# A gated linear attention block with a low-rank feed-forward layer: front by halves, other orders of products, and a second block by pairs

## The chip, the cores and the metric

The kernel runs on eight cores of one Trainium2 chip. Each core computes 512 of the 4 x 1024 tokens, with the 512 tokens ahead of its own as a prefix (cores that hold the first half of a sequence treat a prefix of zeros, so all run the same program). The metric is the device time of the slowest core, in us. The spans and rows come from one profiled execution of the same program.

## The reference

With D = 256, keys 256 and values 512 wide, four heads, chunks of 64 tokens, and a feed-forward layer of 1024 through a rank of 64:

```python
def _L0_attn_ref(x, Wq, Wk, Wv, Wg, gk_w1, gk_w2, gk_b2, g_norm_w, Wo):
    q, k, v = x @ Wq, x @ Wk, x @ Wv
    gk = log_sigmoid(x @ gk_w1 @ gk_w2 + gk_b2) / 16.0
    def step(Hst, inp):                      # per chunk, bi = cumsum of gk in it
        qg, kg = qi * exp(bi) * scale, ki * exp(-bi)
        o = einsum(qg, Hst) + einsum(einsum(qg, kg) * causal, vi)
        Hst = exp(b_last) * Hst + einsum(ki * exp(b_last - bi), vi)
    o = o / rms(o) * g_norm_w                # per head
    g = x @ Wg
    return (o * g * sigmoid(g)) @ Wo
def _L0_ffn_ref(x, U1, V1, b1, U2, V2, b2):
    return (gelu(x @ U1 @ V1 + b1) @ U2) @ V2 + b2
x = x + _L0_attn_ref(_layernorm(x), ...)
x = x + _L0_ffn_ref(_layernorm(x), ...)
```

## The kernel before

Each engine has a program written out by hand, and semaphores hand work from one to the next; an engine takes its instructions in the order of its program. `OWN` and `PRE` are the core's own 512 tokens and the prefix; a tile is 128 tokens, four to a group. Weights and activations that go through the fast matmul are split into a high part (a rounded copy, by ScalarE or VectorE) and a remainder (by VectorE or GpSimd), and a product is the sum of high x high, rest x high and high x rest.

**Front.** SyncE issues most loads (L226 on), ScalarE two (L327). VectorE takes the moments of each token tile (`norm_moments`, L472), GpSimd the reciprocal root (`norm_scale`, L267), and VectorE scales the prefix tiles (`norm`, L487); own tiles are scaled by ScalarE (L338) after VectorE's `norm_shift` (L480). Before the tokens are there, TensorE multiplies zeros (`warm_up`, L925). It transposes the tokens (`transpose_tokens`, L698) into banks of PSUM; ScalarE copies them out as `xT_hi` (`take_xT`, L331), VectorE takes the remainder `xT_lo` (`rest_xT`, L493). From the transposed tokens come keys (`project_T_*`, "wk") and the gate's low rank (`gate_low`, L708, 16 wide, tiled to 128 rows). ScalarE copies the low rank (`take_low`, L343), VectorE its remainder, `gate_z` (L720) multiplies by `w2` (tiled to 128 rows by the host in `small`, split, and one piece moved by a small transfer, `w2_again`, L401), and ScalarE takes softplus (`soft_gates`, L347), two of 512 columns per group.

**Middle.** VectorE sums the gates up (`scan_after`, `scan_cum`); ScalarE takes exponentials. The prefix keys times their decay (`kh`, L541) are transposed to tokens (`to_tokens`, L770), split again (`kh_tok`), and multiplied with the prefix tokens (`prefix_xk`, L778); `border_state` (L792) makes the state at the border from that and `wv`. Own queries, values (`project`, L762, one tile of 128 tokens in a bank; `take_values`, L353, copies it out on ScalarE) and gates follow. There are eight banks, and the value tiles use two in turn.

**Attention and output.** `scores` (L802), VectorE's mask (`probs`, L590), `attend_tile` (probs x values), `key_values`, the states (`next_states`, L600), `attend_state` (queries x states). ScalarE squares, GpSimd takes the root, VectorE gates (`gated`, L610). The gated tiles are transposed (`transpose_y`) and multiplied by `wo`: tiles 0 and 1 as split products (`output_high`, `output_low`), 2 and 3 as plain 32-bit ones (`output`, L866). VectorE adds the residual, takes moments and scales (`second_moments`, `second_norm`).

**Second block.** Per tile TensorE transposes, `first_rank` (L881) multiplies by `u1`; per pair of tiles, `hidden` (L895) fills four banks of 512 with `v1` (split in two, the bias as further rows), ScalarE takes GELU (`gelu`, L386), `contract` (L909) and `finish` (L920) follow, with tokens stored at the end. An order of `hidden`, `contract` and the transposes of the next pair is written out at the end of TensorE's program.

## Time and profile before

| | before |
|---|---|
| median of three runs, us | 82.17 (81.94 to 82.67) |
| profiled execution: span of the slowest core (2), us | 80.2 |
| spans of the other cores, us | 79.2 to 80.1 |
| TensorE matmul busy, us | 71.0 (89%) |
| TensorE weight load busy, us | 59.6 (74%) |
| VectorE, us | 46.6 (58%) |
| ScalarE, us | 39.4 (49%) |
| GpSimd, us | 34.5 (43%) |
| read from HBM, MB | 4.75 |

The span runs from the first to the last instruction of a core; the time contains it and what lies around it. TensorE's share is high all through, but it is an average, and a matmul that multiplies zeros counts as busy; so each stretch is read by itself. In the rows, PE is TensorE, PEld its weight load, ACT ScalarE, DVE VectorE, POOL GpSimd, SP SyncE. L12 is line 12 of the kernel. A time in brackets is how long the engine stood idle ahead of the row, and what ended it.

### The profile page before, as it was taken

How to read it: one execution, taken by the hardware profiler on the slowest of the kernel's cores; microseconds unless marked ns; L12 is line 12 of the kernel's file. 1: busy time of each engine (PE TensorE's matmuls, PEld its weight loads, DVE VectorE, ACT ScalarE, POOL GpSimd, SP SyncE). 2: the span in 40 equal slices, each digit the busy share in tenths (PEclk: the TensorE clock that was granted, in tenths of full speed). 3: DMA queues.
4: the chain of work that ended last, by engine and by line, in shares of the span. 5: the costliest groups of instructions: out<-in, count | busy, mean ns of one | idle time of the engine just before them, and what ended most of it. 6: DMA issues, size and time to landing. Idle time of an engine off the chain costs nothing.

```text
span 80.2 us, 1395 instructions; the slowest of 8 cores (79.2 to 80.2 us)
## 1 busy us (share of the span) xinstructions
PE 71.0 (89%) x504; PEld 59.6 (74%) x504; DVE 46.6 (58%) x121; ACT 39.4 (49%) x95; POOL 34.5 (43%) x54
## 2 busy tenths in 40 slices
PE   4999569799999994869999999999999897999950
PEld 4999438588888882569799998788996886678620
DVE  0142579339950899892059995097996895250370
ACT  1533142967579648890450003998528337529000
POOL 5543146860069803996960000688038708200000
DMA  0969999999400000000000000000000000000033
GB/s 7 288 96 160 225 370 331 329 283 196 109 0 0 0 4 0 0 4 0 12 0 0 0 0 0 0 0 0 8 0 0 0 0 0 8 0 0 0 129 133
DMA packets 3159, 5.40 MB, mean 67 GB/s; under 512 B 368, under 2 KB 1936, under 8 KB 3152
## 3 DMA queue, kind: packets, MB, share of 16 engines
q1 hardware_dynamic: 2816, 4.85, 22.0%
q10 hardware_dynamic: 336, 0.46, 2.3%
q8 instruction: 4, 0.07, 0.4%
q14 instruction: 3, 0.02, 0.1%
HBM read 4.75 MB, written 0.52 MB: 66 GB/s over the span
## 4 chain that ended last, share of the span: by engine, by line
PE 52%; DVE 20%; DMA 8%; ACT 8%; issue 3%; POOL 3%; SPq 2%; POOLq 1%; DVEq 0%
DMA x_pre<-x_pre_dram 8%; PE bank L737 6%; PE bank L830 5%; PE bank L915 5%; PE bank L788 4%; PE bank L694 4%; PE bank L696 3%; PE bank L695 3%; PE bank L840 3%; PE bank L716 3%; DVE xn_own L637 3%; PE bank L806 2%; PE bank L923 2%; PE bank L885 2%; DVE cum L516 2%
## 5 line engine op out<-in xcount | busy, mean ns | idle before, releaser
L928 PE MATMUL bank<-zeros 128*128 128x128 f32 x66 | 9.2, 306 | 1.1 <-POOL zeros L245 1.1
L928 PEld LDWEIGHTS bank<-zeros 128*128 128x128 f32 x66 | 8.9, 221 | 1.1 <-POOL zeros L245 1.1
L368 ACT ACTIVATE sq<-bank 128x128 f32<-128x128 f32 x16 | 4.2, 293 | 8.4 <-PE bank L840 8.3
L619 DVE SCALAR_TENSOR_TENSOR gate<-bank,rrms,gate 128x128 f32<-128x128 f32 x16 | 4.5, 344 | 3.3 <-POOL rrms L313 2.7
L475 DVE BATCH_NORM_STATS2 stats_pre<-x_pre 128x6 f32<-128x256 f32 x4 | 1.7, 427 | 7.4 <-DMA x_pre<-x_pre_dram 7.4
L597 DVE COPY_PREDICATED probs<-causal,bank 128x512 f32<-128x512 uint32 x4 | 2.7, 726 | 4.6 <-PE bank L806 4.6
L264 POOL TENSOR_TENSOR wg_lo<-wg,wg_hi 128x1024 fp32r<-128x1024 f32 x1 | 3.4, 3436 | 3.6 <-DVE wg_hi L470 3.6
L264 POOL TENSOR_TENSOR wv_lo<-wv,wv_hi 128x1024 fp32r<-128x1024 f32 x1 | 2.6, 2618 | 5.3 <-ACT wv_hi L394 5.3
L311 POOL TENSOR_TENSOR meansq<-ssq,eps_sum 128x4 f32<-128x4 f32 x4 | 0.8, 204 | 9.4 <-ACT sq L368 9.4
L694 PE MATMUL bank<-wv_hi,xT_own_hi 128*128 128x512 f32 x8 | 3.3, 414 | 1.3 <-ACT vals L355 1.3
L359 ACT ACTIVATE gate<-bank 128x512 f32<-128x512 f32 x4 | 2.5, 624 | 3.5 <-PE bank L696 3.5
L905 PE MATMUL bank<-lowT_own,v_hi 128*128 128x256 f32 x16 | 4.2, 298 | 0.0
L313 POOL TENSOR_TENSOR rrms<-meansq,neg_half 128x4 f32<-128x4 f32 x4 | 4.0, 1010 | 0.3
L870 PE MATMUL bank<-wo,wg 128*128 128x256 f32 x16 | 4.1, 380 | 0.0
L830 PE MATMUL bank<-vals,probs 128*128 128x128 f32 x32 | 4.1, 281 | 0.0
L830 PEld LDWEIGHTS bank<-vals,probs 128*128 128x128 f32 x32 | 3.7, 191 | 0.3 <-issue 0.3
L906 PE MATMUL bank<-lowT_pre,v_lo 128*128 128x256 f32 x16 | 3.9, 281 | 0.0
L318 POOL TENSOR_TENSOR var<-mv,eps 128x1 f32<-128x1 f32 x4 | 0.9, 225 | 6.5 <-DVE mv L633 6.5
L368 ACT ACTIVATION_READ_ACCUMULATOR sq<-bank 128x1 f32 x16 | 3.6, 225 | 0.0
L905 PEld LDWEIGHTS bank<-lowT_own,v_hi 128*128 128x128 f32 x16 | 3.0, 189 | 0.7 <-DVE lowT_own L644 0.7
L694 PE MATMUL bank<-wg_hi,xT_own_hi 128*128 128x512 f32 x8 | 3.4, 430 | 0.0
L637 DVE TENSOR_SCALAR xn_own<-x_own,mv,rstd 128x256 f32<-128x256 f32 x4 | 2.4, 610 | 1.7 <-POOL rstd L320 1.6
(176 smaller groups left out, 205.9 us busy)
## 6 DMA issues: line engine op xcount, KB each, us to landing
x_pre<-x_pre_dram SPq DMA_DIRECT2D x4, 128.0 KB, 4.7
x_own<-x_own_dram SPq DMA_DIRECT2D x2, 256.0 KB, 8.2
wv<-wv_dram SPq DMA_DIRECT2D x1, 512.0 KB, 9.2
wg<-wg_dram SPq DMA_DIRECT2D x1, 512.0 KB, 9.0
wo<-wo_dram SPq DMA_DIRECT2D x1, 512.0 KB, 9.8
v<-v_dram SPq DMA_DIRECT2D x1, 512.0 KB, 11.6
out<-x_pre SPq DMA_DIRECT2D x4, 128.0 KB, 2.1
wq<-wq_dram ACTq DMA_DIRECT2D x1, 256.0 KB, 6.1
```

Of the source, the lines that this page charges most:

```text
L264: pool.tensor_tensor(flat(split[name][1][:, :, :]), flat(raw[name][:, :, :]), flat(split[name][0][:, :, :]).bitcast(F32), ALU.subtract).th ...
L313: pool.tensor_tensor(rrms[:, j, :], meansq[:, j, :], neg_half[:, :], ALU.pow).then_inc(rrms_done, 1)
L368: s = act.activation(sq[:, hh, e], banks[SCORE_BANK[pair][hh]][:, e], ACT.Square, accum_out=ssq[:, j, 2 * m + hh:2 * m + hh + 1])
L619: yj = dve.scalar_tensor_tensor(out=y[:, j, e], in0=banks[SCORE_BANK[pair][hh]][:, i * dv:(i + 1) * dv], scalar=rrms[:, j, 2 * m + hh:2 * ...
L637: dve.tensor_scalar(x2n[:, j, :], x2[:, j, :], mv2[:, j, 0:1], rstd2[:, j:j + 1], ALU.subtract, ALU.mult).then_inc(x2n_done, 1)
L694: mm(dst, left[0], right[0], start=first, stop=False)
L737: s = mm(banks[bank[m]][:, :], split[name][w][:, k, m * P:(m + 1) * P], xT_p[g][t][:, k, :], start=(w == t == k == 0), stop=(w == 1 and k ...
L830: s = mm(banks[SCORE_BANK[pair][hh]][:, i * dv:(i + 1) * dv], probs[:, hh, i, :], vals[:, j, h * dv:(h + 1) * dv], start=(i == 0), stop=Fa ...
L870: s = mm(banks[PROJ_BANK[j]][:, 0:D], yT[j][:, h * P:(h + 1) * P], raw["wo"][:, h, :], start=(h == 0), stop=(h == HEADS - 1))
L905: mm(h, split["v1"][0][:, 2 * b + i, :], pT[:, t], start=True, stop=False)
L915: s = mm(banks[LOW2_BANK[pair]][hh * RF:(hh + 1) * RF, 0:PT], u2[:, fc, :], hT[pair][:, fc, :], start=(b == 0), stop=(b == 3))
L928: mm(banks[WARM_BANK][:, 0:P], zeros[:, :], zeros[:, :], start=True, stop=True)
```

## The change

**Loads.** SyncE's order becomes prefix tiles 0 and 1, wk, prefix tiles 2 and 3, the own tokens, wv, wq, wg, wo, and the second block's weights; wq moves to it from ScalarE's queue, where a plain 16 x 256 w2 stands behind the constants instead. The bias b1 becomes a column of the constants, so its load and its rows of v1 go. **Front.** TensorE itself copies w2 to eight groups of 16 rows, by a product with a repeated identity (`spread_w2`); ScalarE and VectorE split the result, and `w2_again` goes. Of 28 + 5 warm-ups 12 + 12 + 3 are left, with the spread between. Transposes, high and rest products and `gate_low` take 256 tokens at a time. **Middle.** wv's high part is copied ahead of the prefix's softplus; values stand ahead of queries, with four banks for four tiles; wq's parts come later. **Attention and output.** The masked scores have a buffer for each pair; states and their products move up; output tiles 2 and 3 are split products too. **Second block.** First rank and hidden products take a pair of tiles in two blocks of 64 rows, in plain 32 bits; GELU takes 256 columns and the bias.

Loads, GpSimd, ScalarE, VectorE and the new helpers (the order of VectorE and ScalarE in the front is shown by rows further down):

```diff
-            load_tokens(PRE, x_pre)
...
+            load_prefix(0)
+            load_prefix(1)
             load("wk", raw["wk"][:, :, :], wk_d)
-            load_tokens(OWN, x_own)
+            load_prefix(2)
+            load_prefix(3)
+            load_own(0)
+            load_own(1)
             load("wv", raw["wv"][:, :, :], wv_d)
+            load("wq", raw["wq"][:, :, :], wq_d)
             load("wg", raw["wg"][:, :, :], wg_d)
             load("wo", raw["wo"][:, :, :], wo_d)
+            load("u1", u1[:, :, :], u1_d)
             load("v1", v1[:, :, :], v1_d)
...
+            norm_scale(PRE, (0, 1), 1)
+            norm_scale(PRE, (2,), 2)
+            norm_scale(PRE, (3,), 3)
             weight_lo("wk")
+            norm_scale(OWN, (0, 1), 1)
+            norm_scale(OWN, (2, 3), 2)
+            weight_lo("wv")
             weight_lo("wq")
-            pool.wait_ge(after_done, MC)
-            weight_lo("wv")
+            pool.memset(probs[:, 1, :, :, :], 0.0).then_inc(probs_zero, 1)
...
-            def gelu(pair, bs):
-                for b in bs:
-                    act.wait_ge(h_ps, 4 * pair + b + 1)
-                    act.activation(flat(hT[pair][:, 2 * b:2 * b + 2, :]), banks[H_BANK[b]][:, :], ACT.Gelu_apprx_tanh).then_inc(gelu_done, 1)
+            def gelu(pair, fcs):
+                for fc in fcs:
+                    act.wait_ge(h_ps, FC * pair + (fc // 4 + 1) * 4)
+                    both = H_BANK[fc // 4]
+                    act.activation(hT[pair][:, fc, :].rearrange("p (a t) -> p a t", a=2), bank[:, both:both + 2, (fc % 4) * P:(fc % 4 + 1) * P],
+                                   ACT.Gelu_apprx_tanh, bias=b1[:, fc:fc + 1]).then_inc(gelu_done, 1)
...
-            act.activation(w2_split[:, :], w2, ACT.Copy).then_inc(w2_hi, 1)
             act.activation(neg_bias[:, :], gate_bias, ACT.Copy, scale=-1.0).then_inc(neg_done, 1)
-            act.wait_ge(w2_lo, 1)
-            act.dma_start(w2_split[3 * LOW:4 * LOW, :].bitcast(F32), w2_split[LOW:2 * LOW, :].bitcast(F32)).then_inc(w2_again, 16)
-            weight_hi("wq")
+            act.wait_ge(w2_ps, 1)
+            act.activation(w2_split[0:3 * LOW, :], banks[W2_BANK][0:3 * LOW, 0:DK], ACT.Copy).then_inc(w2_hi, 1)
...
             take_values(0)
+            take_values(1)
...
-            take_values(1)
-            for b in range(2):
-                act.wait_ge(kh_tok_ps, b + 1)
-                act.activation(flat(kh_tok[0][:, 2 * b:2 * b + 2, :]), banks[KH_TOK_BANK[b]][:, :], ACT.Copy).then_inc(kh_tok_hi, 1)
-            take_values(2)
-            take_values(3)
+                act.wait_ge(kh_tok_ps, m + 1)
+                act.activation(flat(kh_tok[0][:, 2 * m:2 * m + 2, :]), banks[KH_TOK_BANK[m]][:, :], ACT.Copy).then_inc(kh_tok_hi, 1)
+                take_values(2 + m)
...
+            dve.memset(w2_split[3 * LOW:4 * LOW, :].bitcast(F32), 0.0).then_inc(w2_zero, 1)
+            dve.wait_ge(consts, 1)
+            dve.tensor_copy(spread[:, :, :], ident[0:R, 0:R].unsqueeze(1).to_broadcast([R, P // R, R])).then_inc(spread_done, 1)
...
+            def first_low(pair):
+                dve.wait_ge(p_ps, pair + 1)
+                dve.tensor_copy(pT[:, pair, :], banks[P_BANK[pair]][:, 0:P]).then_inc(pT_done, 1)
...
+            def spread_w2():
+                pe.wait_ge(in_of["w2"], 16)
+                pe.wait_ge(spread_done, 1)
+                mm(banks[W2_BANK][:, 0:DK], spread[:, :, :].rearrange("p a b -> p (a b)"), w2[:, :], start=True, stop=True).then_inc(w2_ps, 1)
...
+            def first_rank(pair):
+                pe.wait_ge(x2nT_done, 2 * pair + 2)
                 for k in range(KC):
-                    s = mm(banks[P_BANK[j]][:, 0:P], u1[:, k, :], x2nT[:, k, j * P:(j + 1) * P], start=(k == 0), stop=(k == KC - 1))
+                    for i in range(2):
+                        j = 2 * pair + i
+                        s = mm(banks[P_BANK[pair]][i * RF:(i + 1) * RF, 0:P], u1[:, k, :], x2nT[:, k, j * P:(j + 1) * P],
+                               start=(k == 0), stop=(k == KC - 1))
...
+            def hidden(pair, fcs):
+                pe.wait_ge(pT_done, pair + 1)
+                for fc in fcs:
+                    if pair > 0 and fc % 4 == 0:
+                        pe.wait_ge(gelu_done, fc + 4)
+                    for i in range(2):
+                        r = slice(i * RF, (i + 1) * RF)
+                        s = mm(banks[H_BANK[fc // 4] + i][:, (fc % 4) * P:(fc % 4 + 1) * P], v1[r, fc, :], pT[r, pair, :], start=True, stop=True)
+                    s.then_inc(h_ps, 1)
```

TensorE's order:

```diff
             pe.wait_ge(zeros_done, 1)
-            warm_up(20)
+            warm_up(12)
             pe.wait_ge(consts, 2)
-            warm_up(8)
-            transpose_tokens(PRE)
-            warm_up(5)
-            project_T_high("wk", PRE, KPRE_BANK)
-            gate_low(PRE)
-            project_T_rest("wk", PRE, KPRE_BANK)
-            transpose_tokens(OWN)
-            pe.wait_ge(w2_again, 16)
+            spread_w2()
+            warm_up(12)
+            transpose_tokens(PRE, 0)
+            warm_up(3)
+            project_T_high("wk", PRE, KPRE_BANK, 0)
+            gate_low(PRE, 0)
+            project_T_rest("wk", PRE, KPRE_BANK, 0)
+            transpose_tokens(PRE, 1)
+            project_T_high("wk", PRE, KPRE_BANK, 1)
+            gate_low(PRE, 1)
+            project_T_rest("wk", PRE, KPRE_BANK, 1)
+            transpose_tokens(OWN, 0)
+            transpose_tokens(OWN, 1)
+            project_T_low("wk", PRE, KPRE_BANK, kpre_ps)
             gate_z(PRE)
-            project_T_low("wk", PRE, KPRE_BANK, kpre_ps)
-            project_T_high("wk", OWN, K_BANK)
-            gate_low(OWN)
-            project_T_rest("wk", OWN, K_BANK)
+            pe.wait_ge(xT_lo[OWN], 1)
+            project_T_high("wk", OWN, K_BANK, 0)
+            project_T_high("wk", OWN, K_BANK, 1)
+            gate_low(OWN, 0)
+            gate_low(OWN, 1)
+            project_T_rest("wk", OWN, K_BANK, 0)
+            project_T_rest("wk", OWN, K_BANK, 1)
             project_T_low("wk", OWN, K_BANK, k_ps)
             pe.wait_ge(soft_done[PRE], MC)
             gate_z(OWN)
-            project_T("wq", OWN, Q_BANK, q_ps)
-            for j in (0, 1):
-                pe.wait_ge(soft_done[OWN], j + 1)
-                project("wv", j, V_BANK[j], v_ps)
+            project("wv", 0, V_BANK[0], v_ps)
+            project("wv", 1, V_BANK[1], v_ps)
+            pe.wait_ge(soft_done[OWN], 1)
+            project("wv", 2, V_BANK[2], v_ps)
             pe.wait_ge(kh_done, MC)
             for b in range(2):
                 to_tokens(lambda m, j: tile(kh, m, j), KH_TOK_BANK[b], (2 * b, 2 * b + 1), kh_tok_ps)
-            for j in (2, 3):
-                pe.wait_ge(v_done, j - 1)
-                project("wv", j, V_BANK[j], v_ps)
-            pe.wait_ge(v_done, NT)
+            pe.wait_ge(soft_done[OWN], 2)
+            project("wv", 3, V_BANK[3], v_ps)
+            pe.wait_ge(v_done, 2)
+            project_T_high("wq", OWN, Q_BANK, 0)
+            project_T_high("wq", OWN, Q_BANK, 1)
+            project_T_rest("wq", OWN, Q_BANK, 0)
+            project_T_rest("wq", OWN, Q_BANK, 1)
+            project_T_low("wq", OWN, Q_BANK, q_ps)
+            pe.wait_ge(v_done, 3)
             prefix_xk()
+            pe.wait_ge(v_done, 4)
             project("wg", 0, G_BANK[0], g_ps)
             pe.wait_ge(kg_done, MC)
...
             scores(0)
             scores(1)
             border_state()
-            attend_tile(0)
             key_values()
-            attend_tile(1)
-            attend_state(0)
+            pe.wait_ge(state_done, 1)
             project("wg", 1, G_BANK[1], g_ps)
-            attend_state(1)
+            attend_tile(0, True)
+            attend_state(0, False)
+            attend_state(1, True)
+            attend_tile(1, False)
             pe.wait_ge(gate_done, 1)
...
             output_high(0)
-            transpose_y(2)
             output_low(0)
             output_high(1)
+            transpose_y(2)
             output_low(1)
             transpose_y(3)
-            output(2, range(HEADS))
+            output_high(2)
+            output_low(2)
             transpose_x2n(0)
-            output(3, (0,))
             transpose_x2n(1)
+            output_high(3)
             first_rank(0)
-            output(3, (1,))
+            output_low(3)
+            hidden(0, range(FC))
+            transpose_x2n(2)
+            contract(0, (0, 1))
+            transpose_x2n(3)
+            contract(0, (2,))
             first_rank(1)
-            output(3, (2, 3))
-            hidden(0, (0, 1))
-            transpose_x2n(2)
-            hidden(0, (2, 3))
-            first_rank(2)
-            transpose_x2n(3)
-            contract(0, (0, 1))
-            first_rank(3)
-            contract(0, (2, 3))
-            hidden(1, range(4))
+            contract(0, (3,))
+            hidden(1, range(FC))
             contract(1, range(4))
             finish(0)
```

VectorE in the front, before: the prefix is `xn_pre` (scaled) and `xT_pre_lo` (remainder), the own moments are BN_STATS and BN_AGGR.

```order
L490 TENSOR_SCALAR xn_pre<-x_pre,mv_pre,rstd_pre 128x256
L523 TENSOR_TENSOR w_split<-pack,w_split 128x8x16 [waits w1_hi]
L490 TENSOR_SCALAR xn_pre<-x_pre,mv_pre,rstd_pre 128x256 [waits rstd_done_pre]
L490 TENSOR_SCALAR xn_pre<-x_pre,mv_pre,rstd_pre 128x256
L475 BN_STATS stats_own<-x_own 128x6 [waits x_in_own0] x2
L478 BN_AGGR mv_own<-stats_own 128x2 [waits stats_done_own] x2
L475 BN_STATS stats_own<-x_own 128x6 [waits x_in_own1] x2
L478 BN_AGGR mv_own<-stats_own 128x2 [waits stats_done_own] x2
L498 TENSOR_TENSOR xT_pre_lo<-bank,xT_pre_hi 128x2x256 [waits xT_hi_pre]
L484 SCALAR_TENSOR_TENSOR shift<-mv_own,rstd_own 128x2 [waits rstd_done_own]
L498 TENSOR_TENSOR xT_pre_lo<-bank,xT_pre_hi 128x2x256 [waits xT_hi_pre]
```

After the change, from the scaling of the first prefix tiles:

```order
L477 TENSOR_SCALAR xn_pre<-x_pre,mv_pre,rstd_pre 128x256
L462 BN_STATS stats_pre<-x_pre 128x6 [waits x_in_pre2]
L465 BN_AGGR mv_pre<-stats_pre 128x2 [waits stats_done_pre]
L462 BN_STATS stats_pre<-x_pre 128x6 [waits x_in_pre3]
L465 BN_AGGR mv_pre<-stats_pre 128x2 [waits stats_done_pre]
L485 TENSOR_TENSOR xT_pre_lo<-bank,xT_pre_hi 128x2x256 [waits xT_hi_pre]
L477 TENSOR_SCALAR xn_pre<-x_pre,mv_pre,rstd_pre 128x256 [waits rstd_done_pre] x2
L462 BN_STATS stats_own<-x_own 128x6 [waits x_in_own0] x2
L465 BN_AGGR mv_own<-stats_own 128x2 [waits stats_done_own] x2
L462 BN_STATS stats_own<-x_own 128x6 [waits x_in_own1] x2
L465 BN_AGGR mv_own<-stats_own 128x2 [waits stats_done_own] x2
L485 TENSOR_TENSOR xT_pre_lo<-bank,xT_pre_hi 128x2x256 [waits xT_hi_pre]
```

The first remainder now stands ahead of the second scaling and of the own moments, the moments of prefix tiles 2 and 3 behind the scaling of tiles 0 and 1, and the second remainder behind the own moments.

ScalarE from the copy of the prefix's low rank on, before (`soft` is softplus; `e_after`, `enb` and `eb` are exponentials):

```order
L345 ACTIVATE lowT_pre<-bank 128x512 [waits low_ps_pre]
L336 ACTIVATE xT_own_hi<-bank 128x2x256 [waits xT_ps_own] x2
L351 ACTIVATE soft<-bank,neg_bias 128x512 [waits z_ps_pre,neg_done]
L351 ACTIVATE soft<-bank,neg_bias 128x512 [waits z_ps_pre]
L345 ACTIVATE lowT_own<-bank 128x512 [waits low_ps_own]
L394 ACTIVATE wv_hi<-wv 128x1024 [waits in_wv]
L351 ACTIVATE soft<-bank,neg_bias 128x512 [waits z_ps_own] x2
```

And after:

```order
L341 ACTIVATE lowT_pre<-bank 128x512 [waits low_ps_pre]
L332 ACTIVATE xT_own_hi<-bank 128x2x256 [waits xT_ps_own] x2
L387 ACTIVATE wv_hi<-wv 128x1024 [waits in_wv]
L347 ACTIVATE soft<-bank,neg_bias 128x512 [waits z_ps_pre,neg_done]
L347 ACTIVATE soft<-bank,neg_bias 128x512 [waits z_ps_pre]
L341 ACTIVATE lowT_own<-bank 128x512 [waits low_ps_own]
L387 ACTIVATE wq_hi<-wq 128x512 [waits in_wq]
L347 ACTIVATE soft<-bank,neg_bias 128x512 [waits z_ps_own] x2
```

The copy `wv_hi` moves from between the low rank and the second softplus to ahead of the first; `wq_hi` comes to its old place.

TensorE from the last value tile (L694 to L696) to the prefix product (L788), before; the queries (L737, wq) stand ahead of all values there, and the third value tile and the transposes of the decayed prefix keys ahead of these rows:

```order
L696 MATMUL bank<-wv_hi,xT_own_lo 128x512
L694 MATMUL bank<-wv_hi,xT_own_hi 128x512 [waits lo_wv,hi_wv,v_done]
L695 MATMUL bank<-wv_lo,xT_own_hi 128x512
L696 MATMUL bank<-wv_hi,xT_own_lo 128x512
L694 MATMUL bank<-wv_hi,xT_own_hi 128x512
L695 MATMUL bank<-wv_lo,xT_own_hi 128x512
L696 MATMUL bank<-wv_hi,xT_own_lo 128x512
L788 MATMUL bank<-kh_tok_hi,xn_pre_hi 128x256 [waits xn_lo,kh_tok_hi,xn_hi,v_done]
L788 MATMUL bank<-kh_tok_hi,xn_pre_hi 128x256
L788 MATMUL bank<-kh_tok_hi,xn_pre_hi 128x256 [waits kh_tok_hi]
```

And after, from the last product of the last value tile (L674) over the queries (L719, wq) to the prefix product (L765):

```order
L674 MATMUL bank<-wv_hi,xT_own_lo 128x512
L719 MATMUL bank<-xT_own_hi,wq_hi 128x256 [waits xT_hi_own,hi_wq,v_done]
L719 MATMUL bank<-xT_own_hi,wq_hi 128x256 x3
L719 MATMUL bank<-xT_own_hi,wq_hi 128x256 [waits xT_hi_own,hi_wq]
L719 MATMUL bank<-xT_own_hi,wq_hi 128x256 x3
L719 MATMUL bank<-xT_own_lo,wq_hi 128x256 [waits xT_lo_own]
L719 MATMUL bank<-xT_own_lo,wq_hi 128x256 x3
L719 MATMUL bank<-xT_own_lo,wq_hi 128x256 [waits xT_lo_own]
L719 MATMUL bank<-xT_own_lo,wq_hi 128x256 x3
L719 MATMUL bank<-xT_own_hi,wq_lo 128x512 [waits lo_wq]
L719 MATMUL bank<-xT_own_hi,wq_lo 128x512 x3
L765 MATMUL bank<-kh_tok_hi,xn_pre_hi 128x256 [waits xn_lo,kh_tok_hi,xn_hi,v_done]
```

All queries now stand between the last value tile and the prefix product. The third and the fourth value tile no longer wait for an emptied bank (`v_done`); that wait stands at the queries, for the first two tiles, and at the prefix product, for the third.

## Rows read from the trace of the kernel before

**Rows 1.** Spans per core, with the mean granted clock
```profile
core 2: 80.2 us, clock 1.000
```

**Rows 2.** Chain of waits in order of time, core 2: start us, us, what
```profile
2.17 6.72 DMA x_pre<-x_pre_dram
...
16.01 0.91 PE bank L737 x4
```

**Rows 3.** Timeline, TensorE, cores 1, 1, 1, 2: start us, us, instruction [idle before]
```profile
1.06 9.36 PE L928 MATMUL bank<-zeros 128*128 128x128 f32 x56 [1.06 <-POOL zeros L245]
10.25 1.23 PE L704 MATMUL bank<-ident,xn_pre 128*128 128x128 f32 x8
11.32 1.28 PE L928 MATMUL bank<-zeros 128*128 128x128 f32 x10
...
1.06 7.91 PE L928 MATMUL bank<-zeros 128*128 128x128 f32 x56 [1.06 <-POOL zeros L245]
```

**Rows 4.** Warm-ups' line, core 1: ns min/median/max, start; window 6 to 7: busy (records)
```profile
L928 PE MATMUL bank<-zeros x66: 275/275/581, 1.1 to 12.3; 128*128 128x128 f32 x66
...
6.00:7.00 1.00, 1.00 (x7) 1.00 (x7) 1.00 0.79 79
```

**Rows 5.** Timeline, core 1, ScalarE
```profile
10.89 1.22 ACT L336 ACTIVATE xT_pre_hi<-bank 128x512 fp32r<-128x512 f32 x2 [0.53 <-PE bank L704]
13.63 2.08 ACT L341 ACTIVATE xn_own<-x_own,shift,rstd_own 128x256 f32<-128x256 f32 x4 [1.52 <-DVE shift L484]
15.62 0.58 ACT L345 ACTIVATE lowT_pre<-bank 128x512 fp32r<-128x512 f32 x1
16.91 1.09 ACT L336 ACTIVATE xT_own_hi<-bank 128x512 fp32r<-128x512 f32 x2 [0.72 <-PE bank L704]
17.88 1.27 ACT L351 ACTIVATE soft<-bank,neg_bias 128x512 f32<-128x512 f32 x2
...
21.07 1.06 ACT L394 ACTIVATE wv_hi<-wv 128x1024 fp32r<-128x1024 f32 x1
```

**Rows 6.** Timeline, core 1, VectorE
```profile
10.25 0.73 DVE L490 TENSOR_SCALAR xn_pre<-x_pre,mv_pre,rstd_pre 128x256 f32<-128x256 f32 x2 [0.60 <-POOL rstd_pre L273]
11.13 0.75 DVE L475 BATCH_NORM_STATS2 stats_own<-x_own 128x6 f32<-128x256 f32 x2
...
12.87 0.66 DVE L498 TENSOR_TENSOR xT_pre_lo<-bank,xT_pre_hi 128x512 fp32r<-128x512 f32 x1
```

**Rows 7.** Timeline, core 2, softplus of the prefix and the decayed prefix keys
```profile
18.36 1.27 ACT L351 ACTIVATE soft<-bank,neg_bias 128x512 f32<-128x512 f32 x2
...
26.42 1.29 DVE L541 TENSOR_TENSOR e_after<-bank,e_after 128x512 f32<-128x512 f32 x2 [3.32 <-ACT e_after L418]
```

**Rows 8.** Groups by line and form, core 2: count, busy us, mean ns, idle before
```profile
L351 ACT ACTIVATE soft<-bank,neg_bias 128x512 f32<-128x512 f32 x4 | 2.5, 690 | 0.5 <-PE bank L725 0.5
...
L806 PE MATMUL bank<-qg,enb 64*128 64x128 f32 x32 | 2.1, 278 | 0.0
...
L806 PEld LDWEIGHTS bank<-qg,enb 64*128 64x128 f32 x32 | 1.9, 188 | 0.2 <-issue 0.2
...
L378 ACT ACTIVATE x2nT<-bank 128x256 f32<-128x256 f32 x4 | 1.5, 383 | 1.9 <-PE bank L878 1.8
```

**Rows 9.** Timeline, core 2, TensorE, its two stalls in the middle
```profile
32.37 0.50 PE L694 MATMUL bank<-wv_hi,xT_own_hi 128*128 128x512 f32 x1 [1.32 <-ACT vals L355]
...
34.72 0.74 PE L788 MATMUL bank<-kh_tok_hi,xn_pre_hi 128*128 128x256 f32 x4 [0.69 <-ACT vals L355]
```

**Rows 10.** Timeline, core 2, TensorE, first hidden product and last products
```profile
64.97 0.36 PE L905 MATMUL bank<-lowT_own,v_hi 128*128 128x256 f32 x1
...
75.25 1.99 PE L923 MATMUL bank<-v,qT 128*128 128x256 f32 x8
```

**Rows 11.** DMA issues of ScalarE's queue: count, KB each, median us to landing
```profile
pack<-small_dram ACTq DMA_DIRECT2D x1, 161.5 KB, 3.1
...
w_split<-w_split ACTq DMA_DIRECT2D x1, 32.0 KB, 6.5
```

## The prediction before the run

> **What bounds the kernel now.** I read the spans of the cores first, then the chain of waits in order of time, then the timeline of single cores stretch by stretch. The profiled execution spans 80.2 us on its slowest core, core 2 [rows 1]; the three timed runs have a median of 82.17 us, so about 1.97 us lie outside the span, and I add them to every span. Four stretches matter.
>
> The chain begins with 6.72 us of waiting for the prefix tokens, to 8.89 [rows 2]. That looks like a load-bound front, but it is not so on every core. On core 1 the 56 records of the opening warm-ups run from 1.06 us and take 9.36 us, and the first transpose follows at 10.25; core 2 is through the same 56 in 7.91 [rows 3]. Single records explain it. A record lasts 0.58 us at its longest and 0.28 at its median, and in core 1's seventh microsecond (6 to 7) 7 of them touch the window: at 0.58 each and one start every d, that is (1 + 0.58)/d = 7 to 8, so d is about 0.21 [rows 4]. The ten later ones stand (1.28 - 0.28)/9 = 0.11 apart [rows 3, 4]. So a record costs 0.21 us until a moment that differs from core to core, and 0.11 after it. For core 1 the front is bound by warm-ups, not by loads.
>
> From the first transpose T the front is a chain of hand-overs. On core 1 ScalarE's first softplus of the prefix starts at 17.88, T + 7.6 [rows 5]; on core 2, which waits for its tokens, at 18.36 [rows 7]. From that softplus S everything is a rigid chain: core 2 starts its last products at 75.25, S + 56.9 [rows 7, 10]. In the middle of it TensorE stands still twice, 1.32 and 0.69 us, because ScalarE has not emptied two value banks [rows 9].
>
> **The front: it gets later.** Twelve warm-ups, the spread, and twelve warm-ups are 24 + 24 records of 128 columns and two of 256, worth 52; before it was 56. Four records at 0.11 make T 0.45 us earlier: 9.8 on core 1. No load is in the way: prefix tiles 2 and 3 need their statistics by about 10, and core 2, the latest, had its last tile at 8.89 [rows 2]; wk, 256 KB, now lies ahead of that tile, but the own tokens behind it. VectorE's new order, though, puts the remainder of half 0 ahead of the scaling of tiles 2 and 3, and both, with the own tokens' moments, ahead of the remainder of half 1. From T:
> - to the copy of half 0: 10.89 - 10.25 = 0.64, and the copy 0.60, two of them in 1.22 [rows 3, 5];
> - remainder of half 0: 0.66 less 0.06 of overlap [rows 6];
> - scaling of tiles 2 and 3: 0.65 (0.73 with its end) [rows 6];
> - moments of four own tiles: 12.87 - 11.13 = 1.74 [rows 6];
> - remainder of half 1, 0.60, and shift and hand-over, 0.20;
> - ScalarE scales four own tiles: 15.62 - 13.63 = 1.99 [rows 5];
> - copy of the gate's low rank, 0.49 to the next start (the 512-column copies': 1.09 - 0.60);
> - both own halves 0.99, then, new at this place, the copy of wv, 1.06 less 0.10 [rows 5].
>
> The sum is 0.64 + 0.60 + 0.60 + 0.65 + 1.74 + 0.80 + 1.99 + 0.49 + 0.99 + 0.96 = 9.5. S comes at 9.8 + 9.5 = 19.3 against 18.36 on core 2: **+0.9 us**. wk early gives nothing, since T hangs on warm-ups and statistics.
>
> The new load of w2 is 16 KB; no such load is in the trace. It goes out second on its queue, at about 1.3, and the spread needs it when the first twelve warm-ups are done: at 24 x 0.21 + 1.06 = 6.2. From below: the constants, first on that queue with ten times the bytes, landed after 3.1 us, which would be 4.4 for w2, in time and at no cost. From above: the 32 KB that the queue moves later took 6.5 us [rows 11], which would be 7.8. Then T is 7.8 + 0.2 + 24 x 0.11 = 10.7 at the fast pace, 0.9 later, and 13.0 at the slow one. I take no cost: its place in the queue and the idle time of the loads are those of the constants.
>
> **The middle: the stalls go.** From S to the finished prefix keys it is S + 9.0 to 9.4, as before (18.36, and 26.42 plus 1.29) [rows 7]. Then TensorE has the transposes, 0.8, the last values, 1.4 (six at 0.23), all of the queries, 2.8 (worth twelve at 0.23), and only then the prefix product; four records of 512 columns take 0.91, 0.23 each [rows 2]. The values' copies on ScalarE now have 2.8 us of queries as cover, and the prefix product starts at 9.1 + 0.8 + 1.4 + 2.8, S + 14.1, where before it was 34.72, S + 16.4 [rows 9]. What is late next is the second copy of the transposed keys on ScalarE, some 0.1 later: **-2.2 us**. If that cover were gone, the two stalls would come back, 2.0 us of it.
>
> **Attention and the output.** The state products move ahead, and the second pair's mask no longer waits for a shared buffer; TensorE shows no gap there, so the order alone gives no more than hand-overs. Output tiles 2 and 3 were 16 records of 256 unsplit columns, a form that shows 8 in 1.99 [rows 10], and become 24 split ones of half 0.23, 2.8 us; against that VectorE gains two remainders of 0.66. From the last gating on, VectorE carries the chain, so of the 1.2 us little arrives. I take **-0.3 us** up to the hidden layer (below: nothing; above: 1.2).
>
> **Second block.** The hidden products change from weights split in two to 64-row products in pairs; that form exists in the scores, 32 records in 2.1 us [rows 8], and a pair's 16 products are 32 such records, about what they cost now. GELU goes from four of 512 columns per pair to eight of 256 with a bias. No row has that form. From below: softplus with a bias of 512 columns stands 1.27 - 0.69 = 0.58 apart, and 256 columns save 0.58 - 0.38 = 0.20 between copies, which gives 0.38 [rows 5, 7, 8]. From above: the own tiles' scaling, 256 columns with two operands by partition, 1.99/4 = 0.50 [rows 5]. I take 0.38, as a GELU has one such operand, like softplus. The first GELU starts 1.2 us after the hidden products (four blocks of a bank, then 0.2); the third copy waits for the end of the products at 2.5; then copy, four GELUs, copy (2.2), first rank, copy and the start of the second half (1.15), 1.2, seven spacings and one GELU (3.1), and the last contraction 0.5: 10.6 us. Before it was 75.25 - 64.97 = 10.3 [rows 10]: **+0.3 us**.
>
> Sum: 0.9 - 2.2 - 0.3 + 0.3 = -1.3; I keep -1.2, since a few hand-overs of 0.1 add up. 80.2 - 1.2 = 79.0 of span, and 79.0 + 1.97 = **81.0 us**.
>
> In the trace a switch from 128-row to 64-row products shows as 0.2 us of the weight loader with nothing to wait for [rows 8]. The Trainium skill, "TensorEngine Tiling (Array Packing)", Key Properties, says that a change of tiling mode drains TensorE, not merely a change of tile. By that rule the second block pays for each switch: the new order has about four more of them, three on the chain, 3 x 0.2 = 0.6 us, and the sum would be 81.6.
>
> **The rivals.**
> - Front on time: S stays at 18.4. For it speaks that half the rank product now lies early and that core 2 waited for tokens, not warm-ups; against it VectorE's order and the new place of wv's copy. 81.0 - 0.9 = 80.1 us.
> - Second block longer: GELU at 0.50 instead of 0.38 costs eleven spacings, 1.3 us, and three switches from 128 to 64 rows at 0.2 another 0.6: 81.6 to 82.9, near 82.2. For it: ScalarE already stands in both halves' chains. Against: softplus has the same single bias.
> - Slower: TensorE takes its work in order, so a spread that waits for w2 holds twelve warm-ups and every transpose behind it. With w2 at 7.8 it is 81.0 + 0.9 = 81.9 at the fast pace and 81.0 + 3.2 = 84.2 at the slow one, 83.1 between them. It decides (over 83.0) from a landing at 8.9 on at the fast pace, and at 6.6 at the slow one. For it: the 6.5 us of a small transfer of that queue; against: the 3.1 of the constants.
>
> **How the numbers follow.** Forecast 0.42 (80.3 to 81.7), front on time 0.20, longer second block 0.27, late w2 0.11. The range is 79.8 to 82.7: it holds the forecast, the front on time, most of the longer second block and the faster half of a late w2. A difference under 1% (0.82 us) can't be told from none here. Faster by over 1% (under 81.35): most of the forecast's own range, 0.28, all of the second, 0.20, a little of the third, 0.04: 0.52. Slower by over 1%: 0.08 of the last and 0.02 of the third: 0.10. The rest, 0.38, is within 1%.
>
> **What would show it.** Right: on the core with the slowest warm-ups the first transpose near 9.8 and the first prefix softplus 9.5 us later, wv's copy directly ahead of it; no TensorE gap for value banks between the keys' transposes and the prefix product; 256-column GELUs 0.38 apart; the last products 54 to 55 us after the softplus. Wrong: a softplus before 18.4 on all cores, a new gap at the prefix product (keys' copy or remainder), GELUs at 0.45 or more, or the spread waiting for w2.

## The result and the profile after

| | before | after |
|---|---|---|
| median, us (4 runs each) | 82.09 (81.94 to 82.67) | 84.45 (84.29 to 84.76) |
| ratio to before, 95% interval | | 1.0277 (1.0228 to 1.0326) |
| span of the slowest core, us | 80.2 (core 2) | 83.0 (core 4) |
| mean granted clock of that core | 1.000 | 0.957 |
| TensorE busy, us | 71.0 | 73.4 |

The executions of a kernel fall into a faster and a slower state, and the ratios use the faster one alone, which leaves two runs each of e5 and e8.

The change makes the kernel 2.8% slower, and the 84.45 us lie outside the forecast range. The page's second part for core 4 already says where: TensorE stands still in slice 12, and the granted clock is at half for three slices behind it. The rows are the busy tenths of TensorE and the clock in 40 equal slices:

```profile
PE   4999994999906999999999999999998899999950
...
PEclk9999999999995559999999999999999999999999
```

To find the stage, the starts of the same steps on core 1, read from the timelines of both kernels (core 1 carried the working of the front):

| core 1, start of | before | after | step before | step after |
|---|---|---|---|---|
| first prefix transpose T | 10.25 | 10.08 | | |
| first softplus S | 17.88 | 19.73 | 7.63 | 9.65 |
| decayed prefix keys | 25.95 | 30.18 | 8.07 | 10.45 |
| prefix product | 34.23 | 37.71 | 8.28 | 7.53 |
| scores | 39.34 | 42.72 | 5.11 | 5.01 |
| first hidden product | 64.50 | 66.99 | 25.16 | 24.27 |
| last products | 74.80 | 77.68 | 10.30 | 10.69 |

The front took 9.65, where 9.5 was worked out, and the last three steps about what was expected or less. The middle did not: the step from the softplus to the decayed keys grew by 2.4 us, where no change was expected, and the next one fell by 0.75 only. The timeline of VectorE and GpSimd on core 4 after the change, in that stretch:

```profile
19.12 2.40 POOL L268 TENSOR_TENSOR wv_lo<-wv,wv_hi 128x1024 fp32r<-128x1024 f32 x1 [4.08 <-ACT wv_hi L387]
19.73 2.87 DVE L495 TENSOR_TENSOR_SCAN after<-one,soft 128x512 f32<-128x512 f32 x1 [0.55 <-ACT soft L347]
22.03 1.63 POOL L268 TENSOR_TENSOR wq_lo<-wq,wq_hi 128x512 fp32r<-128x512 f32 x1 [0.51 <-ACT wq_hi L387]
...
23.60 0.95 POOL L290 MEMSET probs<- 128x1024 f32 x1
24.77 0.70 DVE L490 TENSOR_TENSOR lowT_own<-bank,lowT_own 64x512 fp32r<-64x512 f32 x1
```

and the source views of the scans' line, before (core 2) and after (core 4): ns of the shortest, median and longest, first and last start.

```profile
L508 DVE TENSOR_TENSOR_SCAN after<-one,soft x2: 1200/1208/1216, 19.2 to 20.4; 128x512 f32<-128x512 f32 x2
```

```profile
L495 DVE TENSOR_TENSOR_SCAN after<-one,soft x2: 2219/2545/2871, 19.7 to 22.5; 128x512 f32<-128x512 f32 x2
```

The same two scans take 2.87 and 2.22 us instead of 1.2 each. The first ends at 22.60, 1.08 behind the end of GpSimd's subtraction of wv (19.12 + 2.40 = 21.52): it did next to nothing while that ran. The second ends at 24.74, 1.08 behind the end of wq's (22.03 + 1.63 = 23.66). Behind the scans, in VectorE's order, stands the remainder of the own low rank, and TensorE needs it. The timeline of TensorE on core 4:

```profile
21.59 1.09 PE L719 MATMUL bank<-xT_own_hi,wk_lo 128*128 128x512 f32 x4
25.57 1.19 PE L709 MATMUL bank<-lowT_own,w_split 128*128 128x512 f32 x2 [2.88 <-issue]
26.56 0.63 PE L672 MATMUL bank<-wv_hi,xT_own_hi 128*128 128x512 f32 x1
26.98 0.63 PE L673 MATMUL bank<-wv_lo,xT_own_hi 128*128 128x512 f32 x1
...
32.28 0.40 PE L672 MATMUL bank<-wv_hi,xT_own_hi 128*128 128x512 f32 x1
```

and the windows of core 4, whose column behind POOL is the granted clock:

```profile
22.00:24.00 2.00, 0.69 (x3) 0.20 (x2) 2.00 (x2) 0.00 (x0) 1.97 (x2) 1.00 0.00 0
24.00:26.00 2.00, 0.43 (x1) 0.46 (x2) 1.94 (x3) 0.00 (x0) 0.55 (x1) 0.66 0.00 0
26.00:28.00 2.00, 2.00 (x6) 1.52 (x6) 0.19 (x1) 1.61 (x3) 1.73 (x1) 0.50 0.00 0
28.00:30.00 2.00, 2.00 (x7) 1.52 (x6) 0.32 (x1) 1.99 (x3) 0.65 (x1) 0.50 0.00 0
30.00:32.00 2.00, 2.00 (x7) 1.63 (x6) 2.00 (x9) 0.80 (x3) 0.00 (x0) 0.64 0.02 4
32.00:34.00 2.00, 2.00 (x14) 1.73 (x14) 2.00 (x12) 1.84 (x4) 0.00 (x0) 1.00 0.00 0
```

TensorE stands for 2.88 us, its clock falls to half (1.2 GHz), and the value products behind the gap stand 0.42 us apart instead of 0.23, until about 31.3. The gap is 2.88 to 2.90 us on all eight cores, but core 4 stays at half about twice as long as the others (mean clock 0.957 against 0.974 to 0.979), and it is the slowest although its softplus, at 18.94, is one of the earliest.

The cause suggested by the rows is one line of the diff: `pool.wait_ge(after_done, MC)` ahead of wv's subtraction is gone. In the kernel before, GpSimd had no subtraction in flight while VectorE ran these scans. There the wait was not the only thing that kept the two apart, as the group of that subtraction on core 2 before the change shows:

```profile
L264 POOL TENSOR_TENSOR wv_lo<-wv,wv_hi 128x1024 fp32r<-128x1024 f32 x1 | 2.6, 2618 | 5.3 <-ACT wv_hi L394 5.3
```

The 5.3 us of idle time ahead of it end with ScalarE's copy of wv, which runs there from 21.54 to 22.60, when the scans (to 21.56) are over. The change puts that copy ahead of the softplus and wq's behind it, so that the inputs of both subtractions are ready while the scans run; by these rows the missing wait matters only together with that. The kernel before without the wait was not timed.

### The profile page after: what moved, and what is told of

Its sections match the earlier page's. It is cut to its first block, busy times and chain, and to the rows that moved or that the text cites. A ratio compares the mean times of both kernels' runs of the same rounds, so it can differ in the third digit from the quotient of the medians.

```text
span 83.0 us, 1519 instructions; the slowest of 8 cores (81.4 to 83.0 us)
## 1 busy us (share of the span) xinstructions
PE 73.4 (88%) x566; PEld 60.9 (73%) x566; DVE 48.9 (59%) x116; ACT 40.3 (49%) x99; POOL 32.0 (39%) x55
## 3 DMA queue, kind: packets, MB, share of 16 engines
q1 hardware_dynamic: 2880, 4.79, 19.1%
## 4 chain that ended last, share of the span: by engine, by line
PE 70%; DVE 11%; ACT 9%; issue 5%; POOL 1%; ACTq 0%; POOLq 0%
PE bank L897 9%; PE bank L719 8%; PE bank L672 6%; PE bank L673 5%; PE bank L674 5%; PE bank L807 5%; PE bank L875 4%; PE bank L765 3%; ACT hidden L382 3%; PE bank L884 3%; ACT xn_own L337 3%; PE bank L820 2%; PE bank L783 2%; PE bank L892 2%; PE bank L709 2%
## 5 line engine op out<-in xcount | busy, mean ns | idle before, releaser
L897 PEld LDWEIGHTS bank<-zeros 128*128 128x128 f32 x54 | 7.7, 229 | 1.4 <-POOL zeros L249 1.1
L495 DVE TENSOR_TENSOR_SCAN after<-one,soft 128x512 f32<-128x512 f32 x2 | 5.0, 2545 | 0.5 <-ACT soft L347 0.5
L364 ACT ACTIVATE hidden<-bank 128x128 f32<-128x128 f32 x16 | 4.2, 287 | 2.3 <-PE bank L820 2.3
L347 ACT ACTIVATE soft<-bank,neg_bias 128x512 f32<-128x512 f32 x4 | 2.5, 684 | 4.4 <-PE bank L709 4.4
L382 ACT ACTIVATE soft<-bank,pack 128x256 f32<-128x256 f32 x8 | 3.2, 476 | 2.9 <-PE bank L875 2.9
L875 PEld LDWEIGHTS bank<-pT,v 64*128 64x128 f32 x64 | 3.7, 188 | 0.6 <-DVE pT L623 0.4
L875 PE MATMUL bank<-pT,v 64*128 64x128 f32 x64 | 4.1, 278 | 0.0
L673 PE MATMUL bank<-wv_lo,xT_own_hi 128*128 128x512 f32 x8 | 4.1, 511 | 0.0
L382 ACT ACTIVATE hidden<-bank,pack 128x256 f32<-128x256 f32 x8 | 3.0, 489 | 1.9 <-PE bank L875 1.9
L674 PE MATMUL bank<-wv_hi,xT_own_lo 128*128 128x512 f32 x8 | 4.0, 494 | 0.0
```

Of the source, the lines that this page charges most:

```text
L364: s = act.activation(sq[:, hh, e], banks[SCORE_BANK[pair][hh]][:, e], ACT.Square, accum_out=ssq[:, j, 2 * m + hh:2 * m + hh + 1])
L382: act.activation(hT[pair][:, fc, :].rearrange("p (a t) -> p a t", a=2), bank[:, both:both + 2, (fc % 4) * P:(fc % 4 + 1) * P], ACT.Gelu_ap ...
L495: dve.tensor_tensor_scan(after[:, m, 1:], one[:, 0:1].to_broadcast([P, T]), soft[PRE][:, m, :], 0.0, ALU.mult, ALU.add).then_inc(after_don ...
L673: mm(dst, left[0], right[1], start=False, stop=False)
L674: return mm(dst, left[1], right[0], start=False, stop=last)
L875: s = mm(banks[H_BANK[fc // 4] + i][:, (fc % 4) * P:(fc % 4 + 1) * P], v1[r, fc, :], pT[r, pair, :], start=True, stop=True)
```

## The experiments

Each is timed against the kernel before on the same chip. Theory A is the collision of VectorE and GpSimd (a VectorE instruction that reads two operands from SBUF, the on-chip memory, stands still while GpSimd's subtraction reads there); the rivals are a late softplus, the fall of the clock by itself, and, for the middle's gain, the order of one engine or the other.

### e1_scan_wait: the one wait put back

```diff
             norm_scale(OWN, (2, 3), 2)
+            pool.wait_ge(after_done, MC)
             weight_lo("wv")
```

> The changed kernel with one line back: GpSimd waits for the prefix's two sums along the tokens (scans, after_done) before it subtracts wv's high part. Theory A (the scan reads two operands from SBUF and stands still for as long as GpSimd's subtraction reads SBUF): the two scans take 1.2 us each again instead of 2.87 and 2.22, the own low rank is ready 2.6 us earlier, TensorE's 2.88 us of idle time ahead of the own gate products shrinks below 0.6 and no stretch is at half the clock. wv's remainder then ends only about 5.9 us after the softplus and the first values wait some 0.7 us for it. From softplus to prefix product 14.8 instead of 18.0; time 81.4 (80.8 to 82.0). Rival B (the scans are slow for another reason, and what costs is wv's copy ahead of the softplus): scans stay near 5.0 together, time within 0.5 of 84.4.

Measured: 81.99 us, ratio to before 1.0016 (0.9990 to 1.0043). One line gives back the whole loss, though not more. Core 1, VectorE, GpSimd and TensorE:

```profile
19.40 2.34 DVE L496 TENSOR_TENSOR_SCAN after<-one,soft 128x512 f32<-128x512 f32 x2 [0.55 <-ACT soft L348]
21.83 2.36 POOL L268 TENSOR_TENSOR wv_lo<-wv,wv_hi 128x1024 fp32r<-128x1024 f32 x1 [7.12 <-DVE after L496]
24.33 0.47 PE L673 MATMUL bank<-wv_hi,xT_own_hi 128*128 128x512 f32 x1 [1.05 <-POOL wv_lo L268]
26.75 2.40 POOL L293 TENSOR_TENSOR xn_pre_lo<-xn_pre,xn_pre_hi 128x1024 fp32r<-128x1024 f32 x1
27.60 1.69 DVE L504 TENSOR_TENSOR_SCAN cum<-one,soft 128x64 f32<-128x64 f32 x1
```

Both scans together take 2.34 again, and the clock is 1.000 on all cores. From softplus (18.61) to prefix product (33.60) it is 15.0, where 14.8 was expected, and the time came out at the upper end of its range. The rows show two things that can account for it, neither tried alone: values ahead of queries need wv's remainder early, and TensorE waits 1.05 us for it, where 0.7 was expected; and GpSimd's later work is pushed back into the next scans, so that the first of them, of 64 columns, takes 1.69 us instead of the 0.28 that it takes in the kernel before.

### e2_before_overlap: the collision put into the kernel before

```diff
             weight_lo("wk")
+            pool.wait_ge(soft_done[PRE], 1)
             weight_lo("wq")
```

> The kernel before, with one wait added: GpSimd subtracts wq's high part only once the prefix's first softplus is done, so that this one subtraction (1.29 us) runs into the first scan. Theory A: the first scan's record grows from 1.2 to 2.2 to 2.5 us, the second stays at 1.2, the own low rank and all behind it come 1.0 us later; time +1.0 (0.6 to 1.6), 83.2. Rival B: both scans stay at 1.2 and the time is that of before within 0.3.

Measured: 82.76 us, ratio 1.0107 (1.0063 to 1.0151), 0.8 us. Core 5:

```profile
19.01 1.29 POOL L264 TENSOR_TENSOR wq_lo<-wq,wq_hi 128x512 fp32r<-128x512 f32 x1 [2.98 <-ACT soft L352]
19.11 2.28 DVE L509 TENSOR_TENSOR_SCAN after<-one,soft 128x512 f32<-128x512 f32 x1
```

The first scan grows from 1.2 to 2.28, on all eight cores between 2.27 and 2.29; the second stays at 1.2. So a subtraction of 1.29 us on GpSimd stops the scan for 1.1, in a kernel in which nothing else differs. Theory A holds; that the softplus or the order of TensorE slows the scans is out.

### e3_fill: the gap kept, TensorE kept busy in it

```diff
             pe.wait_ge(soft_done[PRE], MC)
+            warm_up(12, V_BANK[1])
             gate_z(OWN)
```

> The changed kernel with twelve products of zeros (24 records) in the gap ahead of the own gate products, so that TensorE is not idle there; the scans are left as slow as they are. It shows what the fall of the clock costs by itself. If the clock matters: values stand 0.23 apart instead of 0.43, softplus to prefix product 16.5 instead of 18.0, time 82.9 (82.2 to 83.4). If only the lateness of the low rank matters: the values are faster, but the prefix product waits for the decayed keys and the time stays within 0.4 of 84.4.

Measured: 83.45 us, ratio 1.0178 (1.0124 to 1.0232), a little above the expected 82.2 to 83.4. The windows of core 4 show the clock at full speed where it was at half:

```profile
24.00:26.00 2.00, 1.83 (x13) 1.51 (x13) 1.77 (x3) 0.30 (x1) 0.28 (x2) 1.00 0.00 0
26.00:28.00 2.00, 2.00 (x10) 1.65 (x9) 0.00 (x0) 1.98 (x3) 2.00 (x1) 1.00 0.00 0
28.00:30.00 2.00, 2.00 (x9) 1.31 (x7) 0.99 (x2) 1.99 (x5) 0.31 (x1) 1.00 0.00 0
```

From softplus to prefix product it is 17.0 there (18.58 to 35.54) and 17.0 on core 1, where the changed kernel needs 18.0 on core 1 and 19.1 on core 4. In ratios to before, e1 takes 2.6 points off the 2.8 and e3 takes 1.0; with the two intervals those 1.0 can be 0.3 to 1.7. So a part of the loss goes through the clock, on core 1 one of the three microseconds between e1's 15.0 and the 18.0, and the rest is the lateness of the low rank.

### e4_early_wv: wv split early, so that no subtraction meets a scan

```diff
             norm_scale(PRE, (3,), 3)
-            weight_lo("wk")
             norm_scale(OWN, (0, 1), 1)
             norm_scale(OWN, (2, 3), 2)
+            pool.wait_ge(shift_done, 2)
+            weight_lo("wk")
             weight_lo("wv")
+            pool.wait_ge(after_done, MC)
             weight_lo("wq")
...
             take_xT(PRE, 0)
+            weight_hi("wv")
             take_xT(PRE, 1)
...
             take_xT(OWN, 1)
-            weight_hi("wv")
```

> The changed kernel with wv's high part copied between the two prefix copies (ScalarE stands idle there for 2.5 us), its remainder on GpSimd behind the own shifts and wk's remainder and so ahead of the scans, and wq's remainder behind the scans. Theory A: the softplus comes 0.9 us earlier, the scans take 1.2 each, no gap ahead of the own gate products beyond 0.6, the values don't wait for wv's remainder; softplus to prefix product 14.1; time 79.6 (78.9 to 80.4), below before. Rival B: only the 0.9 of the softplus, 83.5.

Measured: 80.10 us, ratio 0.9780 (0.9729 to 0.9831). It beats both kernels. Core 0:

```profile
16.73 2.39 POOL L268 TENSOR_TENSOR wv_lo<-wv,wv_hi 128x1024 fp32r<-128x1024 f32 x1
18.89 1.26 ACT L349 ACTIVATE soft<-bank,neg_bias 128x512 f32<-128x512 f32 x2 [0.42 <-PE bank L711]
19.69 2.34 DVE L497 TENSOR_TENSOR_SCAN after<-one,soft 128x512 f32<-128x512 f32 x2
22.48 1.29 POOL L268 TENSOR_TENSOR wq_lo<-wq,wq_hi 128x512 fp32r<-128x512 f32 x1 [3.35 <-ACT wq_hi L389]
```

wv's remainder ends at 19.12, ahead of the scans. From softplus (18.89) to prefix product (33.17) it is 14.3, as the prediction's working for the middle has it (14.1).

### e5_fewer_warm: e4 with five warm-ups ahead of the transposes

```diff
             spread_w2()
-            warm_up(12)
+            warm_up(5)
```

> The version with early wv (e4_early_wv) and five warm-up products instead of twelve between the spread and the first transpose. Theory (on the cores with the latest first transpose the front is bound by the warm-ups, and behind the first transpose it is rigid): the first transpose moves from 9.7 on core 1 and 10.1 on core 7 to about 8.4, when the prefix tiles are scaled; the remainder of half 0 follows, but the scaling of tiles 2 and 3 is held by their moments, so 0.7 to 1.2 us of it arrives; time 79.2 (78.6 to 79.8). Rival (the clock falls behind the shorter warm-ups, or the moments of tiles 2 and 3 bind): 80.1 or more, with a granted clock below 1.0 between 8 and 16 us in the first case.

Measured: 81.07 us, ratio 0.9798 (0.9725 to 0.9872), no gain on e4, where 79.2 was expected. T did move, to 7.4 to 8.3 on all cores, but the slowest span is core 1's 79.2, with a clock of 0.978. ScalarE on cores 2 and 1 tells why:

```profile
10.89 1.06 ACT L389 ACTIVATE wv_hi<-wv 128x1024 fp32r<-128x1024 f32 x1 [1.33 <-DMA wv<-wv_dram]
```

```profile
12.82 1.06 ACT L389 ACTIVATE wv_hi<-wv 128x1024 fp32r<-128x1024 f32 x1 [3.13 <-DMA wv<-wv_dram]
13.78 0.58 ACT L334 ACTIVATE xT_pre_hi<-bank 128x512 fp32r<-128x512 f32 x1
```

On core 1 ScalarE waits 3.13 us for wv with the second prefix copy queued behind; TensorE waits for that copy and its clock falls (0.54 from 16 to 18 us). The wait for wv alone does not decide it: core 3 waits 3.41 us and keeps its clock (1.000), with TensorE busy for 0.72 of the 2 us from 12 on, where core 1's is busy for 0.18. So this run doesn't settle what the warm-ups cost; e10 does.

### e6_wk_late: only wk's subtraction behind the own shifts

```diff
-            weight_lo("wk")
             norm_scale(OWN, (0, 1), 1)
             norm_scale(OWN, (2, 3), 2)
+            pool.wait_ge(shift_done, 2)
+            weight_lo("wk")
             weight_lo("wv")
```

> The changed kernel with GpSimd's subtraction of wk's high part behind the own shifts, as before the change, and nothing else. It separates the front's share of the collisions: there the scaling of prefix tiles 2 and 3 runs beside that subtraction and its pair takes 0.99 to 1.49 us instead of 0.73. Theory A: the pair takes 0.73 again, the softplus comes 0.3 to 0.7 us earlier from the first transpose (9.0 to 9.4 instead of 9.65), the scans stay at 5.0; time 84.0 (83.5 to 84.4). Rival: the front is bound elsewhere (ScalarE's own scaling and copies) and nothing moves by more than 0.2.

Measured: 84.50 us, ratio 1.0268 (1.0215 to 1.0321), as the changed kernel. The scaling of prefix tiles 2 and 3 does take 0.73 instead of 0.99 on core 1, but from T to the softplus it is 9.54 (10.21 to 19.75) instead of 9.65. The rival is right: this smaller collision costs 0.1.

### e7_queries_first: e4 with TensorE's middle as before

```diff
-        V_BANK = (2, 5, 0, 1)
+        V_BANK = (0, 1, 0, 1)
...
             gate_z(OWN)
+            project_T_high("wq", OWN, Q_BANK, 0)
...
+            project_T_low("wq", OWN, Q_BANK, q_ps)
+            for j in (0, 1):
+                pe.wait_ge(soft_done[OWN], j + 1)
+                project("wv", j, V_BANK[j], v_ps)
             pe.wait_ge(kh_done, MC)
...
-            project("wv", 3, V_BANK[3], v_ps)
+            for j in (2, 3):
+                pe.wait_ge(v_done, j - 1)
+                project("wv", j, V_BANK[j], v_ps)
```

> The version with early wv (e4_early_wv) with TensorE's middle as before: queries ahead of the values, and the values in two banks in turn. ScalarE's new order stays. Theory (the queries behind the values are the cover for ScalarE's copies): the two stalls ahead of the last value tiles and the prefix product come back, softplus to prefix product 15.5 to 16.3 instead of 14.3; time 81.6 (81.0 to 82.2). Rival (the stalls went because ScalarE now empties the second value tile ahead of the exponentials, whatever TensorE's order): 14.3 to 14.8, time 80.3.

Measured: 80.58 us, ratio 0.9785 (0.9744 to 0.9826), the same as e4's 0.9780. The value tiles follow one another without a gap although they share two banks; what is left is one wait for the second keys' copy (core 1):

```profile
33.60 0.50 PE L767 MATMUL bank<-kh_tok_hi,xn_pre_hi 128*128 128x256 f32 x2 [0.61 <-ACT kh_tok_hi L423]
```

From softplus to scores it is 19.6 (18.91 to 38.48), against 19.3 in e4 (18.86 to 38.17) and 21.5 before. The rival is right: the queries' place behind the values is not what removed the stalls.

### e8_early_no_waits: wv copied early, GpSimd's order left as in the change

```diff
             take_xT(PRE, 0)
+            weight_hi("wv")
             take_xT(PRE, 1)
...
             take_xT(OWN, 1)
-            weight_hi("wv")
```

> The changed kernel with wv's high part copied early, between the two prefix copies, and GpSimd's order and missing waits left as the change has them. Theory A (a VectorE instruction with two operands in SBUF waits for the whole of a GpSimd subtraction, however small it is): wv's remainder now starts as soon as the last own reciprocal root is done, so the second own shift (0.16 us, two operands in SBUF) stands for up to 2.4 us; softplus 1 to 2 us later than in e4_early_wv; the first scan is free (1.2), the second meets wq's remainder in part; time 82.3 (81.5 to 83.2). Rival (only long instructions collide, and the early copy alone is what helps): the shift stays at 0.16, time 80.3.

Measured: 83.62 us, ratio 1.0149 (1.0049 to 1.0249). The collision has only moved. Core 1:

```profile
15.65 2.36 POOL L268 TENSOR_TENSOR wv_lo<-wv,wv_hi 128x1024 fp32r<-128x1024 f32 x1
15.72 2.31 DVE L471 SCALAR_TENSOR_TENSOR shift<-mv_own,rstd_own 128x2 f32<-128x2 f32 x1 [0.53 <-POOL rstd_own L277]
18.06 1.09 ACT L337 ACTIVATE xn_own<-x_own,shift,rstd_own 128x256 f32<-128x256 f32 x2 [1.74 <-DVE shift L471]
```

A shift of two columns, 0.16 us in the other runs, takes 2.31, because it starts 0.07 behind a subtraction of 2.36. The softplus comes 11.4 us behind T (9.95 to 21.31), against 9.1 in e4. So the early copy alone is no cure; e4's order of GpSimd and its two waits belong to it. Both scans are free here (1.2 each), but wq's subtraction now meets a cast with a single operand, which takes 0.69 us in the changed kernel:

```profile
25.73 1.29 POOL L268 TENSOR_TENSOR wq_lo<-wq,wq_hi 128x512 fp32r<-128x512 f32 x1 [7.73 <-ACT wq_hi L387]
25.89 2.57 DVE L532 CAST xn_pre_hi<-xn_pre 128x1024 fp32r<-128x1024 f32 x1
26.97 0.95 POOL L290 MEMSET probs<- 128x1024 f32 x1
```

It ends at 28.46, 0.54 behind the end of the memset (27.92): it stood still for that too, where the scan of the changed kernel finished beside it.

### e9_old_scalar_order: e7 with ScalarE's middle as before too

```diff
             take_values(0)
-            take_values(1)
...
-                act.wait_ge(kh_tok_ps, m + 1)
-                act.activation(flat(kh_tok[0][:, 2 * m:2 * m + 2, :]), ...)
-                take_values(2 + m)
+            take_values(1)
+            for m in range(MC):
+                act.wait_ge(kh_tok_ps, m + 1)
+                act.activation(flat(kh_tok[0][:, 2 * m:2 * m + 2, :]), ...)
+            take_values(2)
+            take_values(3)
```

> e7_queries_first with ScalarE's order in the middle as before too: the second value tile is emptied behind the four exponentials, then both pieces of the transposed keys, then the other two tiles. What is left of the middle's change is nothing but banks; the front, the scans without collisions and the rest stay. Theory (what made the stalls go is that ScalarE empties the second value tile ahead of the exponentials and takes keys and values between them): the two stalls come back, softplus to scores 21.0 to 21.6 instead of 19.6; time 1.4 to 2.0 above e7, ratio to the kernel before 0.997 to 1.003. Rival (the stalls were only due to the length of the scans and queue of the front in that run): softplus to scores stays under 20, ratio 0.98.

Measured: 81.42 us, ratio 0.9878 (0.9847 to 0.9910), 0.8 us above e7 by the ratios, about half of what was expected; from softplus to scores it is 20.3 (19.64 to 39.95), between theory and rival. Core 3:

```profile
33.38 0.50 PE L676 MATMUL bank<-wv_hi,xT_own_hi 128*128 128x512 f32 x1 [1.23 <-ACT vals L353]
...
34.85 0.73 PE L769 MATMUL bank<-kh_tok_hi,xn_pre_hi 128*128 128x256 f32 x4
```

The first of the two old stalls is back with 1.23 us [rows 9], the second is not: from the start of the last three value products at 34.17 on, TensorE runs through. The difference in the code there is that the prefix product waits for three emptied tiles instead of four. That this wait alone was the second stall was not tried apart.

### e10_warm_wv_later: e5 with wv's copy behind both prefix copies

```diff
-            weight_hi("wv")
             take_xT(PRE, 1)
+            weight_hi("wv")
```

> e5_fewer_warm (five warm-ups ahead of the first transpose) with wv's high part copied behind the second prefix copy instead of ahead of it, so that a late wv no longer holds that copy. Theory (in e5 cores 1, 3, 5 and 7 lost 1.2 to 2.3 us because ScalarE waited for wv, and their clock fell in the wait; the others had their softplus at 17.5): softplus at 17.3 to 18.3 on all cores, no stretch at half the clock, slowest span 77.2; ratio to the kernel before 0.965 (0.955 to 0.975). Rival (the clock falls because of the fewer warm-ups, whatever ScalarE does): some cores still show half clock before 20 us and spans over 78.5; ratio 0.98.

Measured: 79.29 us, ratio 0.9626 (0.9558 to 0.9694), the fastest version. Spans per core, of core 1, the slowest in e5, and of the slowest one now:

```profile
core 1: 77.5 us, clock 1.000
...
core 5: 77.7 us, clock 0.995
```

The softplus comes at 16.9 to 18.3 on all cores, and the mean clocks are 0.995 to 1.000. So in e5 it was the prefix copy held behind the wait for wv, not the fewer warm-ups, that brought the clock down, and the warm-ups do hold the front.

## Why the prediction was wrong

**The front: the working held, its price in the sum was short.** T was given as 9.8 on core 1 and came at 10.08; the step to the softplus was given as 9.5 and took 9.65, with wv's copy directly ahead of it, as the rows of core 1 after the change show:

```profile
6.48 0.89 PE L688 MATMUL bank<-w,spread 16*128 16x256 f32 x2
7.30 2.94 PE L897 MATMUL bank<-zeros 128*128 128x128 f32 x24
10.08 0.60 PE L681 MATMUL bank<-ident,xn_pre 128*128 128x128 f32 x4
...
18.78 1.06 ACT L387 ACTIVATE wv_hi<-wv 128x1024 fp32r<-128x1024 f32 x1
19.73 1.27 ACT L347 ACTIVATE soft<-bank,neg_bias 128x512 f32<-128x512 f32 x2
```

The spread follows the first twelve warm-ups without a wait, so the rival of a late w2 fell. But +0.9 was too small: the last softplus of all cores moved from 18.36 (core 2) to 19.88 (core 3), by 1.5, since T on the latest cores (1, 3, 5) was 10.0 to 10.25 and not 9.8. The spread was counted as four records of 0.11 and held TensorE for 0.82 on core 1 (6.48 to 7.30); its start was worked out as 6.2, where 24 x 0.21 + 1.06 is 6.1, and came at 6.48. The term for the scaling of tiles 2 and 3 was 0.65 and that step is longer beside wk's subtraction, which e6 prices at 0.1.

**The middle: here the step failed.** It is the first sentence of that part: "From S to the finished prefix keys it is S + 9.0 to 9.4, as before". On core 1 the decayed keys start at S + 10.45 instead of 8.07, and with 1.29 for the pair they are finished at S + 11.7 instead of 9.4. The sentence took the duration of the scans from the rows of before as if it belonged to the scan; it belonged to the scan with GpSimd at rest. The diff takes out the wait that would have kept GpSimd at rest and copies wv early enough for its subtraction to start then; the working prices that copy for ScalarE alone (0.96), and neither it nor a rival prices the missing wait. What it costs: 2.7 us in the scans (5.01 for the pair instead of 2.34), through them 2.9 of TensorE's time, and a clock at half behind that. Of its signs, the last products came 57.9 us after the softplus on core 1 (19.73 to 77.68) instead of 54 to 55. e1 shows that the line is worth nearly the whole loss (ratio 1.0016 instead of 1.0277), e2 that the same collision slows the kernel before, e3 that a part of it comes through the clock.

With the line back the kernel still stands 1 us above the forecast (82.0 against 81.0). As an estimate from the rows of the changed kernel and of e1, the other terms give that: front 1.5 instead of 0.9, prefix product at S + 15.0 instead of 14.1, attention and output -1.0 instead of -0.3, second block 0.4 instead of 0.3, together 0.9.

The Trainium skill, "SBUF — State Buffer", section "Who interferes with whom", says that a VectorE instruction with two inputs in SBUF contends with a GpSimd instruction that reads SBUF but not with one that only writes it. The same page of the Trainium skill, in its "Summary: rules for kernel authors", says that of such a pair the second to issue is blocked until the first has finished. The trace agrees: the first scan ends 1.08 us behind the subtraction, GpSimd's subtraction of wq, issued while that scan ran, takes 1.63 instead of 1.29, and the second scan finishes in the 1.08 us behind it while GpSimd's memset of 0.95 runs. By that rule the removed wait was to be read as a price of one blocked instruction after the other.

**The middle's gain: near in size by luck, wrong in cause.** With the scans free and wv split early the prefix product comes at S + 14.3 (e4), 14.1 was worked out; with the wait alone put back it is S + 15.0 (e1), so the changed kernel's own order did not hold the -2.2. And "the values' copies on ScalarE now have 2.8 us of queries as cover" is not why: with the queries back ahead of the values the time is the same (e7). What carries part of it is ScalarE's new order, with the second value tile emptied ahead of the exponentials: undoing that brings one stall back and 0.8 us (e9). What carries the rest stays open.

**Attention and output: -0.3 was too little.** From the prefix product to the first hidden product it is 30.27 before and 29.28 after on core 1, -1.0, inside the bounds that were given (0 to 1.2). No run tried what in it gave more than the 0.3.

**Second block: right.** From first hidden to last products 10.69 instead of 10.30, +0.4 against +0.3. GELU's eight in 3.04, the last alone 0.47, stand (3.04 - 0.47)/7 = 0.37 apart, where 0.38 was taken (core 1):

```profile
71.59 0.47 ACT L382 ACTIVATE soft<-bank,pack 128x256 f32<-128x256 f32 x1
74.00 3.04 ACT L382 ACTIVATE hidden<-bank,pack 128x256 f32<-128x256 f32 x8 [1.95 <-PE bank L875]
```

The price for switches between 128 and 64 rows is not there: the weight loads of all 64 hidden records stand idle for 0.6 us, of which 0.4 is a wait for VectorE (groups by line and form, core 4). Of the drain at a change of mode that the Trainium skill, "TensorEngine Tiling (Array Packing)", Key Properties, states, at most 0.2 us shows ahead of these records, in place of the 0.6 of the second block's rival.

```profile
L875 PEld LDWEIGHTS bank<-pT,v 64*128 64x128 f32 x64 | 3.7, 188 | 0.6 <-DVE pT L623 0.4
```

**The rivals and the range.** Slower had a chance of 0.10, all but 0.02 of it for a late w2. It came from a mechanism that was not on the list.

## What to carry to other kernels

A duration in a profile holds for the neighbours that the instruction had then: where a change takes out a wait on GpSimd, or brings the inputs of its instructions forward, look which VectorE instructions now run beside it, and price the pair as if one stopped the other. A wait that no data needs may be there to keep two engines apart; put it back alone before a large change is given up, since here one line was worth 2.6%, and with two such waits, wv split earlier and fewer warm-ups the same change became 3.7% faster than the kernel before. Of a late operand on TensorE's path count twice: the gap itself, and the products behind it if the clock falls in it.

## What the runs showed that was not expected

- A GpSimd subtraction stops VectorE's instructions with two operands in SBUF whole, however short these are: 0.16 us became 2.31 (e8), a scan of 64 columns 1.69 instead of 0.28 (e1). It stops a cast with one operand as well (0.69 us became 2.23 in e1 and 2.57 in e8), but not the remainder of the own low rank, whose other operand lies in a bank of PSUM: it takes 0.69 beside a subtraction in e1 (21.78 to 22.47).
- The granted clock fell to half behind a gap of 2.88 to 2.90 us on TensorE on all eight cores of the changed kernel, and on core 4 stayed there about twice as long as on the others, behind the same gap; in the kernel before, gaps of 1.32 and 0.69 [rows 9] left it at full speed.
- Fewer products of zeros ahead of the front did not bring the clock down (e10, 0.995 to 1.000 on all cores); in e5 it fell on three of the cores where ScalarE waited over 3 us for a load (0.978 on cores 1, 5 and 7) and not on the fourth (core 3).
